# Mixer of an audio tower: four of sixteen states take their product with B on GpSimd

### What is the reference?

```python
x_dbl = einsum('bld,ed->ble', xi, xproj_w)
dt, Bc, Cc = split(x_dbl, [DT_RANK, DT_RANK + D_STATE])     # D_STATE = 16
delta = softplus(einsum('blr,dr->bld', dt, dt_w) + dt_b)
A = -exp(A_log)
deltaA = exp(delta[..., None] * A)
dBx = delta[..., None] * Bc[:, :, None, :] * xi[..., None]
def step(h, inputs):
    dA_t, dBx_t, C_t = inputs
    h = dA_t * h + dBx_t
    y = einsum('bdn,bn->bd', h, C_t)
    return h, y
```

### What does the change do?

Which engine makes `dBx` and where it lies is changed for states 3, 7, 11 and 15. Their rows of B are now stored to DRAM beside C's, loaded spread over all partitions into a new SBUF tile `Bs` (one DMA per unit), and GpSimd multiplies them by `du` into a new SBUF tile `fed` (`feed`). The scans of these four states read `fed` in SBUF instead of `dbx` in PSUM. TensorE's spreading and VectorE's product are left out for them. `feed` stands in GpSimd's order behind the product of the state three before. `hc` has three buffers instead of four.

```diff
--- before.py
+++ after.py
@@ -591,8 +591,11 @@
     S, CH, K, RANK = 16, 2, 4, 8
     BC = 2 * S
     XR = BC + RANK
-    NDA, NHS, NHC = 4, 4, 4
+    NDA, NHS, NHC = 4, 4, 3
     CG = 4
+    BY_POOL = (3, 7, 11, 15)
+    BY_PSUM = tuple(n for n in range(S) if n not in BY_POOL)
+    NB, NP = len(BY_PSUM), len(BY_POOL)
     with ExitStack() as ctx:
         m = Mem(nc, ctx)
         inw = m.sb("inw", [P, 2, 4 * P])
@@ -621,6 +624,8 @@
         outw, fusw = hs[0][:, :, 0:CH * P], hs[1][:, :, 0:P]
         hc = [m.sb(f"hc{i}", [P, CH, TOK]) for i in range(NHC)]
         Cs = [m.sb(f"Cs{i}", [P, CG, TOK]) for i in range(2)]
+        Bs = [m.sb(f"Bs{d}", [P, NP, TOK]) for d in range(2)]
+        fed = [m.sb(f"m_fed{i}", [P, CH, TOK]) for i in range(2)]
         yb = [m.sb(f"yb{d}", [P, CH, TOK]) for d in range(2)]
         xk = m.sb("m_xk", [P, TOK])
         st = [m.sb(f"mst{i}", [P, SUB, 6]) for i in range(2)]
@@ -637,7 +642,7 @@
         names = ("weights_loaded zeroed exp_alog negA_ready pick_ready wc_done wc_ready taps_ready z_done "
                  "conv_done silu_done z_kept zs_ready xproj_done x40_ready hi_ready mid_ready hi_taken mid_taken rows_ready "
                  "dt_done softplus_done "
-                 "du_ready c_stored c_loaded0 c_loaded1 "
+                 "du_ready b_loaded0 b_loaded1 fed_ready c_stored c_loaded0 c_loaded1 "
                  "bcast_done dA_ready dbx_ready state_ready hc_ready y_step yb_ready xk_ready "
                  "out_done bn_done moments_ready var_eps_ready rstd_ready applied "
                  "gain_chain x_turned x_stored").split()
@@ -690,19 +695,27 @@
 
                 sp.wait_ge(s["x40_ready"], v + 1)
                 apart(sp)
-                sp.dma_start(c_dram[d, :, :], x40[S:BC, :]).then_inc(s["c_stored"], 16)
+                sp.dma_start(c_dram[d, :, :], x40[0:BC, :]).then_inc(s["c_stored"], 16)
                 sp.wait_ge(s["c_stored"], 16 * (v + 1))
                 apart(sp)
 
+            def b_load(v, d):
+
+                after(sp, "fed_ready", NP * (v - 1))
+                apart(sp)
+                sp.dma_start(Bs[d][:, :, :], c_dram[d, BY_POOL[0]:S:BY_POOL[1] - BY_POOL[0], :].partition_broadcast(P)
+                             ).then_inc(s[f"b_loaded{d}"], 16)
+
             def c_load(u, d, k):
 
                 after(sp, "hc_ready", S * u + CG * (k - 1))
                 apart(sp)
-                sp.dma_start(Cs[k % 2][:, :, :], c_dram[d, CG * k:CG * (k + 1), :].partition_broadcast(P)
+                sp.dma_start(Cs[k % 2][:, :, :], c_dram[d, S + CG * k:S + CG * (k + 1), :].partition_broadcast(P)
                              ).then_inc(s[f"c_loaded{k % 2}"], 16)
 
             def prologue():
                 c_store(0, 0)
+                b_load(0, 0)
                 c_load(0, 0, 0)
 
             def unit(T, d, has_next, has_prev):
@@ -712,6 +725,7 @@
                 if has_next:
                     c_store(u + 1, 1 - d)
                     c_load(u + 1, 1 - d, 0)
+                    b_load(u + 1, 1 - d)
 
             drive(sp, prologue, unit, lambda: None)
 
@@ -740,9 +754,19 @@
             def scaled(v, d):
                 pool.wait_ge(s["softplus_done"], CH * (v + 1))
                 if not isinstance(v, int) or v >= 2:
-                    pool.wait_ge(s["dbx_ready"], S * (v - 1))
+                    pool.wait_ge(s["dbx_ready"], NB * (v - 1))
                 nc.gpsimd.tensor_tensor(du[d][:, :, :], dl[d][:, :, :], xs[d][:, :, :], ALU.mult
                                         ).then_inc(s["du_ready"], 1)
+
+            def feed(u, d, j):
+                if j == 0:
+                    pool.wait_ge(s[f"b_loaded{d}"], 16 * (u // 2 + 1))
+                    pool.wait_ge(s["du_ready"], u + 1)
+                if NP * u + j >= 2:
+                    pool.wait_ge(s["state_ready"], S * u + BY_POOL[j - 2] + 1 if j >= 2 else S * (u - 1) + BY_POOL[j - 2] + 1)
+                nc.gpsimd.tensor_tensor(fed[j % 2][:, :, :], du[d][:, :, :],
+                                        Bs[d][:, j:j + 1, :].to_broadcast([P, CH, TOK]), ALU.mult
+                                        ).then_inc(s["fed_ready"], 1)
 
             def from_state(u, n):
                 k = n // CG
@@ -750,7 +774,7 @@
                 if n % CG == 0:
                     pool.wait_ge(s[f"c_loaded{k % 2}"], 32 * u + 16 * (k // 2 + 1))
                 after(pool, "y_step", S * u + n - NHC + 1)
-                nc.gpsimd.tensor_tensor(hc[n % NHC][:, :, :], hs[n % NHS][:, :, :],
+                nc.gpsimd.tensor_tensor(hc[(S * u + n) % NHC][:, :, :], hs[n % NHS][:, :, :],
                                         Cs[k % 2][:, n % CG:n % CG + 1, :].to_broadcast([P, CH, TOK]),
                                         ALU.mult).then_inc(s["hc_ready"], 1)
 
@@ -777,6 +801,8 @@
                 u = 2 * T + d
                 for n in range(S):
                     from_state(u, n)
+                    if n + 3 in BY_POOL:
+                        feed(u, d, BY_POOL.index(n + 3))
                     if has_prev and d == 0:
                         if n == TAIL["root1"]:
                             root(T - 1, 0)
@@ -853,11 +879,14 @@
                                  XT[:, tile_cols(T)], start=True, stop=True).then_inc(s["z_done"], 1)
 
             def bcast(u, d, n):
+                if n in BY_POOL:
+                    return
                 if n == 0:
                     pe.wait_ge(s["rows_ready"], u + 1)
-                after(pe, "state_ready", S * u + n - 1)
+                k = BY_PSUM.index(n)
+                after(pe, "state_ready", S * u + BY_PSUM[k - 2] + 1 if k >= 2 else S * (u - 1) + BY_PSUM[k - 2] + 1)
                 for c in range(CH):
-                    mm = nc.tensor.matmul(dbx[n % 2][:, c, :], pick[:, n, :], rows[d][:, :], start=True, stop=True)
+                    mm = nc.tensor.matmul(dbx[k % 2][:, c, :], pick[:, n, :], rows[d][:, :], start=True, stop=True)
                 mm.then_inc(s["bcast_done"], 1)
 
             def ysum(u, n):
@@ -865,7 +894,7 @@
                 if n == 0:
                     after(pe, "yb_ready", u)
                 for c in range(CH):
-                    mm = nc.tensor.matmul(PY[c][:, :], ident[:, :], hc[n % NHC][:, c, :], start=(n == 0),
+                    mm = nc.tensor.matmul(PY[c][:, :], ident[:, :], hc[(S * u + n) % NHC][:, c, :], start=(n == 0),
                                           stop=(n == S - 1))
                 mm.then_inc(s["y_step"], 1)
 
@@ -1016,7 +1045,7 @@
                     act.wait_ge(s["dt_done"], CH * v)
                     act.wait_ge(s["c_stored"], 16 * v)
                 if not isinstance(v, int) or v >= 2:
-                    act.wait_ge(s["bcast_done"], S * (v - 1))
+                    act.wait_ge(s["bcast_done"], NB * (v - 1))
                 nc.scalar.activation(rows[d][0:BC, :], PI[0][0:BC, :], ACT.Copy).then_inc(s["hi_ready"], 1)
                 nc.scalar.activation(x40[:, :], PI[0][0:XR, :], ACT.Copy).then_inc(s["x40_ready"], 1)
 
@@ -1112,16 +1141,24 @@
 
                 if n == 0:
                     dve.wait_ge(s["du_ready"], u + 1)
-                dve.wait_ge(s["bcast_done"], S * u + n + 1)
-                x = dbx[n % 2][:, :, :]
+                k = BY_PSUM.index(n)
+                dve.wait_ge(s["bcast_done"], NB * u + k + 1)
+                x = dbx[k % 2][:, :, :]
                 nc.vector.tensor_tensor(x, du[d][:, :, :], x, ALU.mult).then_inc(s["dbx_ready"], 1)
 
             def scan(u, d, n):
                 dve.wait_ge(s["dA_ready"], S * u + n + 1)
-                dve.wait_ge(s["dbx_ready"], S * u + n + 1)
+                if n in BY_POOL:
+                    j = BY_POOL.index(n)
+                    dve.wait_ge(s["fed_ready"], NP * u + j + 1)
+                    x = fed[j % 2]
+                else:
+                    k = BY_PSUM.index(n)
+                    dve.wait_ge(s["dbx_ready"], NB * u + k + 1)
+                    x = dbx[k % 2]
                 after(dve, "hc_ready", S * u + n - NHS + 1)
                 nc.vector.tensor_tensor_scan(order(d, hs[n % NHS][:, :, :]), order(d, dA[d][n % NDA][:, :, :]),
-                                             order(d, dbx[n % 2][:, :, :]), 0.0, ALU.mult, ALU.add
+                                             order(d, x[:, :, :]), 0.0, ALU.mult, ALU.add
                                              ).then_inc(s["state_ready"], 1)
 
             def gate(u, d):
@@ -1160,9 +1197,9 @@
                 T_of[0] = T if d == 1 else T - 1
                 for n in range(S):
                     scan(u, d, n)
-                    if n + 1 < S:
+                    if n + 1 < S and n + 1 not in BY_POOL:
                         to_state(u, d, n + 1)
-                    elif has_next:
+                    elif n + 1 == S and has_next:
                         to_state(u + 1, 1 - d, 0)
                     if n == TAIL["gate"] and not (isinstance(u, int) and u == 0):
                         gate(u - 1, 1 - d)
```

(2 more changed lines are left out.)

### Where does the old version spend its time?

One profiled execution on the slowest core, in us unless ns is written; L12 is line 12 of the kernel. 1 busy time (PEld: TensorE's weight loads), 2 busy tenths in 40 slices (PEclk: granted clock), 3 DMA queues, 4 the chain that ended last, 5 costly groups with the idle time before them and its releaser, 6 DMA issues. The chain is left out here.

```text
span 3455.6 us, 38314 instructions
## 1 busy us (share of the span) xinstructions
PE 3044.5 (88%) x11767; PEld 1827.3 (53%) x11767; DVE 2349.1 (68%) x4079; ACT 1711.8 (50%) x3038; POOL 1731.2 (50%) x1385
## 2 busy tenths in 40 slices
PE   8788888378989898898699998899999689999999
PEld 3334444223333343333366665677777567777777
DVE  1588888659999999999534322566565576666665
ACT  0355555155656556565145443555555335554544
POOL 0588888247776777777511000123233235555555
PEclk9899999679999999999799999899999899999999
DMA  1000000022122111211204220433334110000000
GB/s 31 0 5 10 5 10 1 4 75 74 74 74 74 66 70 74 74 72 64 75 0 99 49 49 6 158 111 135 130 115 147 41 39 4 4 4 4 4 4 7
DMA packets 69578, 176.29 MB, mean 51 GB/s; under 512 B 5673, under 2 KB 43434, under 8 KB 56706
## 3 DMA queue, kind: packets, MB, share of 16 engines
q1 hardware_dynamic: 69378, 173.84, 15.6%
HBM read 137.51 MB, written 36.31 MB: 50 GB/s over the span
## 5 line engine op out<-in xcount | busy, mean ns | idle before, releaser
L753 POOL TENSOR_TENSOR hc<-hs,Cs 128x1024 f32<-128x1024 f32 x256 | 603.4, 2360 | 272.6 <-DVE hs L1123 264.6
L1123 DVE TENSOR_TENSOR_SCAN hs<-dA,dbx 128x1024 f32<-128x1024 f32 x256 | 584.6, 2284 | 21.1 <-ACT dA L1047 2.0
L2236 POOL TENSOR_TENSOR x_hl<-x_hf,x_hh 128x512 fp32r<-128x512 f32 x272 | 351.5, 1293 | 355.3 <-ACT x_hh L2375 354.7
L868 PE MATMUL PY<-hc,ident 128*128 128x512 f32 x1024 | 493.2, 604 | 12.4 <-POOL hc L753 10.5
L1047 ACT ACTIVATE dA<-dl,negA 128x510 f32<-128x510 f32 x512 | 339.9, 714 | 318.6 <-DVE hs L1123 318.0
L1117 DVE TENSOR_TENSOR dbx<-du,dbx 128x1024 f32<-128x1024 f32 x256 | 309.0, 1207 | 46.0 <-PE dbx L860 45.4
L2483 DVE TENSOR_TENSOR x_hx<-x_s,xP 128x512 f32<-128x512 f32 x256 | 175.7, 686 | 216.1 <-PE xP L2296 169.3
L2368 ACT ACTIVATE x_s<-xP 128x512 f32<-128x512 f32 x272 | 162.7, 598 | 286.5 <-PE xP L2287 285.8
L868 PEld LDWEIGHTS PY<-hc,ident 128*128 128x128 f32 x1024 | 195.6, 192 | 182.1 <-issue 131.6
L1763 POOL TENSOR_TENSOR th2s<-th,ri 128x256 f32<-128x256 f32 x128 | 79.2, 619 | 383.8 <-DVE ri L2064 383.5
L1480 ACT ACTIVATE hb<-ePH,e_b 128x512 f32<-128x512 f32 x256 | 175.6, 689 | 180.3 <-PE ePH L1370 180.0
(11 more groups left out here) (295 smaller groups left out, 6857.0 us busy)
## 6 DMA issues: line engine op xcount, KB each, us to landing
Cs<-state_outputs SPq DMA_DIRECT2D x64, 1024.0 KB, 4.7
head_dots<-dots SPq DMA_DIRECT2D x32, 1024.0 KB, 4.4
by_head<-head_dots SPq DMA_DIRECT2D x32, 1024.0 KB, 4.8
wb<-token_weights SPq DMA_DIRECT2D x8, 2048.0 KB, 14.2
x_raw<-in_x_w SPq DMA_DIRECT2D x24, 272.0 KB, 3.0
w<-in_tok_w SPq DMA_DIRECT2D x16, 192.0 KB, 2.5
wb<-in_e_w SPq DMA_DIRECT2D x1, 2048.0 KB, 7.8
e_w<-in_e_w SPq DMA_DIRECT2D x1, 2048.0 KB, 13.0
```

Source lines behind the costliest of these rows:

```text
L753: nc.gpsimd.tensor_tensor(hc[n % NHC][:, :, :], hs[n % NHS][:, :, :], Cs[k % 2][:, n % CG:n % CG + 1, :].to_broadcast([P, CH, TOK]), ALU.m ...
L868: mm = nc.tensor.matmul(PY[c][:, :], ident[:, :], hc[n % NHC][:, c, :], start=(n == 0), stop=(n == S - 1))
L1123: nc.vector.tensor_tensor_scan(order(d, hs[n % NHS][:, :, :]), order(d, dA[d][n % NDA][:, :, :]), order(d, dbx[n % 2][:, :, :]), 0.0, ALU. ...
L2236: nc.gpsimd.tensor_tensor(hl[c % 2][:, :], hf[c % 2][:, :], hh[c % 2][:, :], ALU.subtract).then_inc(s["hidden_split"], 1)
```

### How long did it take before?

| | before |
|---|---|
| time, median of 3 runs | 3440.2 us (3436.17 to 3471.31) |
| the profiled execution's own time | 3457.35 us, span 3455.6 us |
| mean granted TensorE clock | 0.958 of full speed |
| busy over the span: PE, DVE, ACT, POOL | 88%, 68%, 50%, 50% |
| mixer, first to last scan | 734.1 to 1680.8 us |

### Faster or slower?

The kernel now needs 1.3% more time.

The kernel became slower: 3496.7 us (median of 4 runs, 3475.85 to 3516.66) against 3450.03 us of the kernel before in the same comparison; the ratio is 1.0133, 95% interval 1.0076 to 1.0189.

The account below looks back on a forecast made before the run. VectorE paced the mixer before; GpSimd was to become the bound at 61.2 us per unit, VectorE needing at most 62.7. The unit was put at 61.9 against 59.4 us, 40 us lost: 3480 us, range 3380 to 3510.

Parts of the forecast that it names:

- VectorE paces the mixer, and four products less per unit could save 16*4.8 = 77 us: Mixer: VectorE is busy 58.1 of 59.4 us per unit; dropping four products with B of 1.207 us each could save 77 us.
- the prediction's other case: Mixer: scans don't exclude GpSimd, the 77 us come nearly whole, 3372 us; chance of faster by over 1%: 0.25.
- An add of two SBUF tensors in the token stage waits for GpSimd and then blocks it; a scan will do the same: Token-stage add took 1.33 us, GpSimd's next product 1.53 instead of 1.27; mixer scans of 2.284 us might take turns likewise.
- GpSimd becomes the bound at 61.2 us per unit: Mixer: GpSimd's 52.0 us of work plus four scans of 2.28 us exceed the 59.4 us unit; 29 us lost.
- 52.0: Mixer: GpSimd's work in us per unit, 42.6 plus 9.4 for four added products of 2.36 us each.
- VectorE waits up to 2.36 us before each of the four scans: Mixer: VectorE, at 53.2 us plus four such waits, needs at most 62.7 us per unit, 53 us lost.
- 61.9 us forecast: Mixer: the unit time chosen by the prediction, against 59.4 us before; 40 us lost in all.
- The spreading DMA and the buffer given up are off the path: Mixer: the DMA that spreads B's rows and the third buffer given up were claimed to be off the path.

### Why was the prediction right?

The main cause of the measured loss: scans with both inputs in SBUF and GpSimd's operations on SBUF take turns. With the four scans' second input put back in PSUM, and all of GpSimd's new work kept, the mixer fell by 72.7 us and the kernel took 3408.3 instead of 3496.7 us, which is faster than before. The loss needed GpSimd's added work as well: with the scans' input left in SBUF and GpSimd's new products left out, the mixer fell by 54.5 us and the kernel took 3431.4 us. (The mixer is counted from its first scan to its last, 946.7 us before and 987.6 after; it has 16 units, each one tile in one direction.)

- *VectorE paces the mixer, and four products less per unit could save 16*4.8 = 77 us.* The first half held (926.7 us busy of 949.0 before, from the first scan to the end of the last). The 77 us did not come even without any turn-taking by the scans: with their second input back in PSUM the mixer was only 31.8 us shorter than before. VectorE's busy time fell by 60.7 us, in part since the layer norm's scaling between two SBUF tiles took 28.2 instead of 15.8 us. Its idle time rose by 28.9 us; it waited 27.8 us for TensorE's spreading of B's rows, which is queued behind sums that wait for GpSimd. So the prediction's other case, that the scans don't exclude GpSimd and the kernel takes 3372 us, was 36 us too hopeful even under its own condition.
- *An add of two SBUF tensors in the token stage waits for GpSimd and then blocks it; a scan will do the same.* It did: the four scans of a unit took 2.943 instead of 2.284 us on average, and 39 of the 64 waited. In the kernel before, with nothing changed but the place of that input, the 64 scans took 3.249 us and the kernel 3509.3 us against 3445.7 us. The Trainium skill, SBUF — State Buffer, section "Who interferes with whom", says that a VectorE instruction with two SBUF inputs contends with a GpSimd instruction that reads SBUF. The Trainium skill, SBUF — State Buffer, section "SBUF: two separate sides", says that whichever of the two starts first gets the shared port pair for its whole instruction. The timeline after the change agrees: a scan begun 1.25 us before the end of GpSimd's product took 3.40 us and ended 2.15 us after it, and GpSimd's next operation ended together with the scan. These runs show the turns; that a port is what the engines share is the Trainium skill's account.
- *GpSimd becomes the bound at 61.2 us per unit, of which 9.1 us are lost behind scans.* (52.0 and four times 2.28 are 61.1; the slip is worth under 2 us in the whole.) The bound is right, its parts less so. GpSimd lost (708.5-603.4) us in its products with C and (17.1-3.2) us in the small adds, 119 us or 7.4 us per unit, since some scans ran while it was idle anyway; and it stayed idle for 50.5 us, 3.2 us per unit, nearly all of it waiting for states from VectorE. The rest of its unit was 51.3 us, against 52.0 forecast.
- *VectorE waits up to 2.36 us before each of the four scans.* It waited 0.66 us on average. That was a bound and not an estimate. What the prediction left out is VectorE's other idle time, 79.3 us in the mixer instead of 22.3: 25.9 us for the spreading, 27.9 us for the last sum of a unit and 8.0 us for GpSimd's new product. The unit was set between 61.2 and 62.7 us without a term for it: 61.9 us forecast, 61.7 us measured, and a loss in the mixer of 40 against 40.9 us. The mechanism was right; that the number came out so close is partly luck, since less was lost behind scans than forecast (7.4 instead of 9.1 us per unit) and more in idle time (3.2 instead of 0.7 us).
- *The spreading DMA and the buffer given up are off the path.* Three buffers alone left the mixer at 946.7 us. After the change the only listed wait of GpSimd in the mixer is 54.4 us for VectorE's states, some 6 us of it ahead of the first scan; none is for a DMA or for TensorE's sums.

### What carries over to other kernels?

Before work is moved from VectorE to GpSimd, count where each VectorE instruction that remains reads its inputs: a tensor that moves from PSUM to SBUF can turn an instruction that overlapped GpSimd into one that excludes it. Whichever engine comes second waits for the rest of the other's instruction: here a scan of 2.26 us took 3.4 us behind a product, and a product of 2.36 us took 4.3 us behind a scan. Look for it in durations, not in idle time: both engines' waits lie inside the busy time, and the shortest and the mean of a group drift apart (2262 and 2943 ns here). And price the gain by the slower partner: taking 77 us of products from VectorE brought 32 us, even without the turns of the scans, when the work landed on an engine whose lateness TensorE handed back.

### What did the runs show of the hardware that was not expected?

Groups of the kernel before and then of the kernel after (busy us, mean ns, idle before):

```profile
L573 POOL TENSOR_TENSOR mve<-mmv,meps 128x4 f32<-128x4 f32 x16 | 3.2, 203 | 12.2 <-DVE mmv L564 12.0
L582 DVE TENSOR_SCALAR mln<-R,mmv,mrs 128x128 f32<-128x128 f32 x32 | 16.9, 588 | 1.5 <-POOL mrs L575 1.5
...
L573 POOL TENSOR_TENSOR mve<-mmv,meps 128x4 f32<-128x4 f32 x16 | 17.1, 1068 | 10.2 <-DVE mmv L564 10.2
L582 DVE TENSOR_SCALAR mln<-R,mmv,mrs 128x128 f32<-128x128 f32 x32 | 30.9, 1024 | 1.5 <-POOL mrs L575 1.5
```

- Even the smallest operation waits: GpSimd's add on 128x4 numbers took 1068 ns on average after the change against 203 ns before, 2.19 us in one case where it stood behind a scan. With the scans' second input back in PSUM it took 203 ns again.
- VectorE's scaling of a 128x128 tile from SBUF to SBUF, with one tensor input, meets GpSimd as well: 588 ns on average before, 1024 ns after, at most 2393 ns and at least 333 ns, while the same operation from PSUM stays at 401 ns. By the Trainium skill, SBUF — State Buffer, section "Who interferes with whom", `tensor_scalar` can enter a mode that uses both ports; the traces agree in that only the form between SBUF tiles grew. In the run with the second input in PSUM it was 977 ns, and in the run without GpSimd's added products 537 ns. So it was long where GpSimd had the added products and short where it had not, wherever the scans read.
- A direct successor mostly wins. With the input in SBUF but GpSimd's added products left out, a scan that follows another scan directly started 2.2 us after it and went ahead of the GpSimd product which that first scan had released: 49 of 64 didn't wait, and the median was 2266 ns. In the kernel before with only the input moved, VectorE's own product stands between the two scans, GpSimd gets in first, 57 of 64 scans waited, and the median was 3372 ns. So the order of instructions had a large part in which engine paid.
